# Magnitude of the third output piece moved from VectorE to ScalarE, and VectorE's last ten operations put in another order

**Trace summary.** The page is one execution under the profiler, slowest core; times in us unless marked ns, Lnnn a source line. Parts: engine busy times, 40 slices in busy tenths (PEclk is TensorE's granted clock), DMA queues, the critical chain, the costliest instruction groups (busy, mean ns, idle before and its releaser), DMA issues.

```text
span 92.7 us, 2657 instructions; the slowest of 8 cores (91.6 to 93.0 us)
## 1 busy us (share of the span) xinstructions
PE 85.0 (92%) x954; PEld 67.4 (73%) x954; DVE 75.5 (81%) x258; ACT 59.2 (64%) x149; POOL 50.8 (55%) x91
## 2 busy tenths in 40 slices
PE   1999999979999999999999999999999799999910
PEld 0337979979999999744568644577899698799900
DVE  0588899998999999987974799079999989967690
ACT  2222899999999999999567208388134035628470
POOL 4055000009187406899799999990034868497600
PEclk9999999999999999999999999999999999999999
DMA  1959960061615334640000000000000000000113
GB/s 38 315 142 345 306 180 32 28 203 27 210 42 196 115 118 103 218 101 12 0 0 4 7 4 0 0 0 0 0 0 0 7 0 0 0 0 4 57 60 110
DMA packets 3168, 6.91 MB, mean 75 GB/s; under 512 B 482, under 2 KB 1876, under 8 KB 2900
## 3 DMA queue, kind: packets, MB, share of 16 engines
q1 hardware_dynamic: 2868, 6.49, 23.2%
q10 hardware_dynamic: 288, 0.27, 0.9%
HBM read 6.23 MB, written 0.53 MB: 73 GB/s over the span
## 4 chain that ended last, share of the span: by engine, by line
POOL 29%; PE 25%; ACT 15%; issue 15%; DVE 10%; DMA 3%; POOLq 0%; ACTq 0%; DVEq 0%
ACT side L603 7%; POOL deg_pow L412 5%; POOL rstd L354 5%; PE ps L1391 4%; POOL adj_own L397 4%; PE ps L1319 3%; PE ps L1286 3%; DMA x_in<-in_x 3%; ACT junk L612 3%; ACT junk L620 3%; POOL xe L434 3%; PE ps L1245 3%; PE ps L1304 3%; PE ps L1416 2%; DVE late L999 2%
## 5 line engine op out<-in xcount | busy, mean ns | idle before, releaser
L354 POOL TENSOR_TENSOR rstd<-ve,half_neg 128x2 f32<-128x2 f32 x16 | 11.7, 730 | 16.3 <-DVE ve L816 16.2
L603 ACT ACTIVATE side<-ps,sd 128x512 fp8e4<-128x512 f32 x32 | 19.2, 721 | 2.0 <-PE ps L1286 1.8
L1319 PE MATMUL ps<-part_lo,late 128*128 128x66 bf16 x128 | 12.6, 193 | 0.5 <-issue 0.5
L1319 PE MATMUL ps<-val,late 128*128 128x66 bf16 x128 | 12.6, 193 | 0.1
L1319 PE MATMUL ps<-rest,late 128*128 128x66 bf16 x128 | 12.6, 193 | 0.0
L1319 PEld LDWEIGHTS ps<-part_lo,late 128*128 128x128 fp8e4 x128 | 11.9, 96 | 0.6 <-issue 0.6
L1319 PEld LDWEIGHTS ps<-val,late 128*128 128x128 fp8e4 x128 | 11.9, 96 | 0.2 <-issue 0.2
L1319 PEld LDWEIGHTS ps<-rest,late 128*128 128x128 fp8e4 x128 | 11.9, 96 | 0.0
L958 DVE TENSOR_REDUCE hv<-ps 128x128 f32<-128x896 f32 x8 | 8.5, 1086 | 3.6 <-PE ps L1367 3.6
L379 POOL TENSOR_TENSOR rest<-val 128x528 f32<-128x528 f32 x2 | 2.8, 1414 | 13.8 <-DVE val L878 13.8
L1416 PEld LDWEIGHTS ps<-rest,adj_tr 128*128 128x128 f32 x64 | 7.4, 192 | 0.4 <-DVE rest L990 0.3
(11 more groups left out here) (151 smaller groups left out, 253.1 us busy)
## 6 DMA issues: line engine op xcount, KB each, us to landing
adj_tr<-in_adj_t SPq DMA_DIRECT2D x2, 1024.0 KB, 9.4
adj_in<-in_adj SPq DMA_DIRECT2D x4, 512.0 KB, 4.4
w_sb<-in_w_nodes SPq DMA_DIRECT2D x1, 448.0 KB, 3.8
out_y<-late SPq DMA_DIRECT2D x3, 128.0 KB, 1.8
x_in<-in_x SPq DMA_DIRECT2D x1, 256.0 KB, 3.8
b_sb<-in_b SPq DMA_DIRECT2D x1, 256.0 KB, 4.1
w_norm<-norm_dram SPq DMA_DIRECT2D x1, 256.0 KB, 3.7
last_sb<-in_last_in SPq DMA_DIRECT2D x1, 193.0 KB, 7.7
```

Of the source, the lines that this page charges most:

```text
L354: G.tensor_tensor(rstd[n][g][:, cut], ve[n][g][:, cut], half_neg[:, cut], ALU.pow).then_inc(pow_ok[n], 1)
L603: last = A.activation(side[n % SIDES][:, t, :].rearrange("p (t n) -> p t n", t=T), scores, ACT.Sign, bias=sd[g][:, 0, h, t:t + 1], scale=- ...
L1319: last = mm(bank(g, B_HEADS[g][q][i // 2])[:, o:o + VAL], pos[g][h][:, t, i * P:(i + 1) * P], parts[g][n][:, t, h, :], start=False, stop=( ...
```

**Timings so far.**

| what | value |
|---|---|
| time, median of 3 runs | 95.77 us (95.52 to 96.44) |
| time of the profiled execution | 95.41 us |
| span of the profiled execution, slowest core | 93.0 us (cores 91.6 to 93.0) |
| mean granted TensorE clock, all cores | 0.991 to 1.000 |
| TensorE busy | 85.0 us (92%) |
| VectorE busy | 75.5 us (81%) |
| ScalarE busy | 59.2 us (64%) |
| GpSimd busy | 50.8 us (55%) |
| last matmul ends, slowest core | 88.8 us |

**Computes.**

```python
def _L3_gnn_ref(x, adj, gamma, beta, W_self, W_neigh):
    ...
    L = eye[None, :, :] - A_norm
    neighbor = jnp.einsum('bij,bjf->bif', L, xn)
    pre = xn @ W_self + neighbor @ W_neigh
    return jax.nn.softplus(pre)
...
x = x + _L3_gnn_ref(h, adj, ...)     # x: 16 graphs x 512 nodes x 128 features
```

**Modification.** ScalarE takes the magnitude of piece 2 (an `Abs` of 128x256), and VectorE's `minus_magnitude(2)` is gone. VectorE now does `laplace` and `minus_magnitude` of pieces 3 and 4 first, and then the base terms and sums.

```diff
-ABS_ON_ACT = (0, 1)
+ABS_ON_ACT = (0, 1, 2)
...
 # ScalarE
             magnitude(1)
             soft_exp(1)
             soft_log(1)
+            magnitude(2)
             soft_exp(2)
             soft_log(2)
             soft_exp(3)
...
 # VectorE
             laplace(2)
-            minus_magnitude(2)
             laplace(3)
+            minus_magnitude(3)
+            laplace(4)
+            minus_magnitude(4)
             base_of(2)
-            laplace(4)
-            minus_magnitude(3)
-            minus_magnitude(4)
+            base_of(3)
             result(2)
-            base_of(3)
             base_of(4)
             result(3)
             result(4)
```

**Outcome.** Change in run time: +1.0%.

The changed kernel took 96.24 us (median of 12 runs, 95.80 to 97.10), and the kernel before took 95.79 us beside it (12 runs, 95.09 to 96.67). The ratio is 1.010, with a 95% interval of 1.007 to 1.013, so it is slightly slower. The two medians lie only 0.45 us apart, which is 0.5%. The profiled execution took 95.97 us, with spans of 91.8 to 93.2 us on the eight cores.

The account below looks back on a forecast made before the run. It took the end as TensorE's last product plus VectorE's queue behind it. An exchange of operations, 0.14 us, and a wait, 0.1 us, made about 0.2 us more, so 96.0 us was forecast, range 95.4 to 96.5.

Parts of the forecast that it names:

- the two terms that made it: Behind the last matmul on VectorE: 0.14 us from exchanging operations and some 0.1 us of waiting by piece 4's magnitude.
- The end is the last product plus VectorE's queue behind it: At the kernel's end: TensorE sets the clock up to 88.8 us, then VectorE is busy without a gap to 90.8 us.
- the prediction's way to a faster kernel: At the last sum: if it hung on ScalarE's chain, the earlier magnitude would bring the end forward up to 0.4 us, to 95.4.
- Taking the magnitude of piece 2 from VectorE frees time only where VectorE then waits for TensorE: Before 88.8 us: piece 3's forming starts about 0.3 us earlier, piece 2's exponential some 0.25 us, but VectorE idles before piece 4's forming.
- The exchange behind the last forming costs 0.14 us: Behind piece 4's forming on VectorE: one magnitude leaves, 0.2 us, and the base of piece 2 enters, 0.34 us; 0.14 us more.
- Piece 4's magnitude waits some 0.1 us for its own forming: On VectorE behind piece 4's forming: its magnitude follows directly and waits for the result, some 0.1 us.
- The forming of piece 4 stays where it was: At the last product's end: nothing moves that product, so piece 4's forming stays at about 88.9 us.
- The last store follows: After the last sum, done at 90.8 us: the last store follows it, with no change of that distance counted.
- Only that stretch moves the time: Whole kernel: earlier gains don't move the last product; only the work behind it counts, about 0.2 us later.

**Why the prediction was right or wrong.**

The main cause of the measured outcome is the new order: it put VectorE's wide base term of piece 2, and a wait for a result, behind the last matmul, where nothing hides VectorE's work. With the order changed alone the last sum ended 2.22 us behind the last matmul, and with the magnitude moved alone 1.93 us, against 1.97 in the kernel before and 2.19 in the changed one. With both parts of the change kept but the wide base term put back ahead of piece 4's forming it was 1.88 us, and the time that of the kernel before (ratio 0.998, 0.993 to 1.002).

The prediction forecast 0.2 us more. It had the mechanism of the lengthening and the two terms that made it, but not the size of the change in time: 0.45 us by the medians, 1.0% by the ratio. Two steps failed. It let the last store follow the last sum at an unchanged distance, and that distance grew by 0.07 us. And it took the time of the slowest of eight cores to move by what one core's VectorE has behind the last matmul, and put everything else at nothing. From the last matmul to the end the profiled cores took 0.28 us more, and the rest of the measured change lies outside that stretch.

Point by point:

- **The end is the last product plus VectorE's queue behind it.** Right for the last sum. ScalarE's last logarithm was done 0.45 us ahead of the last sum's start (0.12 us in the kernel before), so the prediction's way to a faster kernel, a last sum that hangs on ScalarE's chain, did not happen.
- **Taking the magnitude of piece 2 from VectorE frees time only where VectorE then waits for TensorE.** Right. Piece 3's forming starts 0.35 us earlier, counted from the last matmul (0.3 forecast), and ScalarE's exponential of piece 2 0.22 us earlier (0.25 forecast), but in the changed kernel VectorE waits 0.23 and 0.22 us for the products of pieces 3 and 4. With the magnitude moved alone the last sum came only 0.04 us nearer to the last matmul.
- **The exchange behind the last forming costs 0.14 us.** Right to 0.01 (the base term of piece 2 in, one small magnitude out): the 128x256 base term takes 0.33 us to its successor's start, the 128x128 magnitude that left 0.20, so 0.13 us.
- **Piece 4's magnitude waits some 0.1 us for its own forming.** Right: 0.38 us from start to start instead of 0.26, so 0.12 us. With the base term put between the two the last sum came 0.13 us earlier.
- **The forming of piece 4 stays where it was.** Nearly: without a queue ahead of it, it starts 0.04 us behind the last matmul instead of 0.09. These three terms give 0.13 + 0.12 - 0.05 = 0.20 us for the last sum's end, and 0.22 us was measured.
- **"The last store follows".** This step failed: the prediction put the stretch behind the last sum at no change. With one base term instead of two between the sums of pieces 2 and 3, their stores are issued 0.41 us apart instead of 0.60, the issue of piece 3's takes 0.40 us instead of 0.33, and the last store starts 0.27 us behind its sum instead of 0.20. The stretch to the end of the span grew from 2.28 to 2.33 us, where two cores of the kernel before lie at 2.34 and 2.39 us and the other six average 2.25. With the sum of piece 2 put ahead of the base term of piece 3, so that two base terms stand between the sums again, the stretch was 2.25 us and the last store 0.20 us behind its sum. But that sum then waited for the base term right ahead of it, the last sum came at 2.32 us, and nothing was gained. From the last matmul to the end of the span the time grew by 0.28 us (4.25 to 4.52, rounded), where 0.2 was forecast.
- **Only that stretch moves the time.** Failed, as measured. The first comparison gave a ratio of 1.010 (1.007 to 1.013), which by its middle is just over the 1% that the prediction gave as the likely bound. 1% of 95.8 us is 1.0 us, and the stretch behind the last matmul accounts for 0.3. The medians of the same runs are 0.45 us apart. The same kernel again gave 1.001 (0.997 to 1.006), which covers the 1.003 of that stretch and doesn't reach the first interval.

What the first comparison shows beyond the 0.28 us is not a loss ahead of the last matmul, as far as the traces reach: the last matmul ends at 88.10 us on average over the cores before and at 87.86 and 87.92 us in the two profiles of the changed kernel, with single cores between 87.3 and 88.8 us. The spans of the cores in the runs behind the ratios say the same. The shortest of the eight cores, to which scatter adds least, took on average 91.83 us in the kernel before (27 runs), 92.08 and 92.05 us in the changed kernel (12 and 8 runs), 92.15 us with the order changed alone, 91.73 us with the magnitude moved alone and 91.81 us with the base term put back ahead of the last forming. To the kernel before these are +0.25, +0.22, +0.32, -0.10 and -0.02 us, and the stretch behind the last matmul changed by +0.28, +0.30, +0.34, -0.08 and -0.03 us (from unrounded means).

The slowest core, which sets the time, is another matter: in the 12 runs of the changed kernel in the first comparison its span ranged from 93.2 to 95.0 us. By the medians over all runs the changed kernel took 0.45 us more than the kernel before in the first comparison (96.24 against 95.79) and 0.19 us more in the second (96.13 against 95.94), on either side of the 0.28 us. The ratios, which leave out the longest executions, lie further apart, 1.010 and 1.001. So an effect of 0.3% is at the limit of what the device time resolves here. Why the first ratio stands above its own medians and above the 1.003 stays open; the spans of the kernel before in that comparison are not on record.

The Trainium skill, page "Perfetto Trace Analysis", section "Optimizing Scalar/DVE Operations", says that part of an operation's profiled duration overlaps the next instruction. The trace agrees: operations of 0.28 us follow each other after 0.20 us if they don't depend on each other. The Trainium skill, page "VectorE: DVE Perf Modes", section "The DRAIN you can't avoid", tells of chained copies that took the same time with a semaphore after each as with one at the end. Here, with other operations, the measurement differs, and it decides: a wait for the neighbour right ahead cost 0.12 us.

**What to carry to other kernels.**

Behind the last result of the engine that sets the pace, count every operation of the engine that finishes the work; work on what is ready earlier belongs ahead of that result, into the engine's wait (one 128x256 base term there was worth 0.3 us, and with it moved the other engine that feeds the last sum was done only 0.12 us ahead of it, so more of this would soon meet that limit). In that stretch, put an independent operation between one that writes and one that reads it (0.12 us in each of two places). And space the last results so that their stores don't crowd in one queue: a crowded queue started the last store 0.07 us later behind its sum.

**What the runs showed of the hardware that was not expected.**

- An operation on VectorE that waits for the one right ahead of it starts 0.03 to 0.04 us behind that one's recorded end, and an independent one 0.08 us ahead of it. Two places gave the same price, 0.12 us: 0.38 against 0.26 us behind a forming from PSUM, and 0.45 against 0.33 us behind a 128x256 operation.
- The issue of a store on the queue of SyncE took 0.33 us when the one ahead of it lay 0.60 us back and 0.40 us when it lay 0.41 us back, and the next issue began 0.04 us behind its end in either case.
- In the kernel before, the magnitude of piece 2 (128x256) took 0.63 us, where the base term of the same size took 0.41 us a little later. GpSimd was then in the middle of its own sum, which ran from 87.39 to 88.12 us. That the two are connected was not tested; it lies ahead of the last matmul and doesn't bear on the result.
